# The second half of the attention and half of the mixture joined into common units, with silu built from tanh

### What does this kernel compute?

```python
def _L1_attn_ref(hidden_states, qk_w, qk_b, v_w, v_b, hash_a):
    ...
    scores = jnp.einsum('bhqd,bhkd->bhqk', qkh, qkh) / math.sqrt(DH)
    scores = scores + _ialsh_mask(qkh, hash_a)
    probs = jax.nn.softmax(scores, axis=-1)
    ctx = jnp.einsum('bhqk,bhkd->bhqd', probs, vh)
    return ctx.transpose(0, 2, 1, 3).reshape(b, l, d)

def _L1_ffn_ref(hidden_states, Wg, Wu, Wd):
    x = hidden_states.reshape(-1, H)
    def expert_step(acc, w):
        wg, wu, wd = w
        h = jax.nn.silu(x @ wg) * (x @ wu)
        return (acc + h @ wd, None)
    acc, _ = jax.lax.scan(expert_step, jnp.zeros_like(x), (Wg, Wu, Wd))
    return acc.reshape(B, S, H)

x = _layernorm(x + _L1_attn_ref(x, ...), axis=-1)
x = _layernorm(x + _L1_ffn_ref(x, ...), axis=-1)
```

### What does the change do?

The second batch's 64 units and the first 61 of the 64 steps of chunks 0 and 1 become 64 joint units. A joint unit issues the four scores of the next unit together (after all exponentials of the unit before), then this unit's values, then the add, gate and up matmuls of a feed step, which begins at the fourth unit. Scores now have two pairs of PSUM banks, exponentials three buffers; gate and up have one bank each, and the transposes (24 units have one) go through the gate's bank, with gate and up in the other order there. In these units silu(x) is not one activation but a tanh on ScalarE and two products on VectorE. The side work of the groups and of the feed's norms is dealt out to single units. The remaining 67 steps run as before, with silu. Seven experts' weights are split ahead of the joint units, where it was four.

```diff
...
+    JOINT_SLOTS = 2
+    JOINT_EXB = 3
+    BEGIN = 3
+    JOINT_STEPS = UPB - BEGIN
...
-    slot = lambda n: pb[:, 2 * (n % SLOTS):2 * (n % SLOTS) + 2, :]
+    pair_banks = lambda i: pb[:, 2 * i:2 * i + 2, :]
+    slot = lambda n: pair_banks(n % SLOTS if n < UPB * PAIRS else n % JOINT_SLOTS)
+    ex_of = lambda u: ex[:, u % EXB if u < UPB else (u - UPB) % JOINT_EXB, :, :]
     pv_bank = lambda half: pb[:, 6 + half, :]
+    joint_pv = pb[:, 6, :]
+    gate_ps, up_ps = following.joint_gate, following.joint_up
+    side_ps = gate_ps
...
+    def exponential(act, u, pair):
+        n = u * PAIRS + pair
+        act.wait_ge(s_ready, 2 * (n + 1))
+        if pair == 0 and u == UPB:
+            act.wait_ge(pv_done, UPB)
...
+        elif pair == 0 and u >= UPB + JOINT_EXB:
+            act.wait_ge(pv_done, u - JOINT_EXB + 1)
+        nc.scalar.activation(ex_of(u)[:, 2 * pair:2 * pair + 2, :], slot(n), ACT.Exp).then_inc(exp_done, 1)
...
+    def joint_scalar(act):
+        for w in range(UPB):
+            n = w - BEGIN - 1
+            for pair in range(PAIRS):
+                exponential(act, UPB + w, pair)
+            if n >= 0:
+                following.tanh_of(act, n, n % HC, gate_ps)
...
+            if n >= 1:
+                following.high(act, n - 1, (n - 1) % HC)
+        following.tanh_of(act, JOINT_STEPS - 1, (JOINT_STEPS - 1) % HC, gate_ps)
+        following.high(act, JOINT_STEPS - 2, (JOINT_STEPS - 2) % HC)
...
+    def joint_vector(dve):
+        following.norm_in_stats(dve, 0)
+        following.norm_in(dve, 0)
+        following.copy_x(dve, 0, side_ps)
+        following.high_x(dve, 0)
+        following.low_x(dve, 0)
+        split(dve, E - 1)
+        for w in range(UPB):
+            n = w - BEGIN - 1
+            G, at = HG + w // UPG, w % UPG
+            if n >= 0:
+                following.gated_product(dve, n, n % HC, gate_ps, up_ps)
+            if at == 0 and w > 0:
+                take_out(dve, G - 1, 1, side_ps)
+            if at == GT:
+                take_out(dve, G, 0, side_ps)
...
+            if G < NG - 1 and at in (12, 13):
+                pr.take_k(dve, G + 1, at - 12, side_ps)
...
+            if at == UPG - 1:
+                take_pv(dve, G, 1, joint_pv)
+            if n >= 1:
+                following.low(dve, n - 1, (n - 1) % HC)
+            if G < NG - 1:
+                first = 4 if G == HG else 2
+                if first <= at < first + pr.PARTS:
+                    pr.prepare_part(dve, G + 1, at - first)
...
+        following.gated_product(dve, JOINT_STEPS - 1, (JOINT_STEPS - 1) % HC, gate_ps, up_ps)
+        following.low(dve, JOINT_STEPS - 2, (JOINT_STEPS - 2) % HC)
+        following.high_x(dve, 2)
+        following.low_x(dve, 2)
...
+    def joint_tensor(pe):
+        def next_scores(u):
+            pe.wait_ge(exp_done, u * PAIRS)
+            for pair in range(PAIRS):
+                scores(pe, u, pair)
+
+        def joint_values(u):
+            G, half, kt = of_unit(u)
+            pe.wait_ge(exp_done, (u + 1) * PAIRS)
+            if u == UPB:
+                pe.wait_ge(kT_ready, HALVES * (G + 1))
+            elif kt == 0:
+                pe.wait_ge(oT_ready, HALVES * G + half)
+            values(pe, u, joint_pv)
+
+        def turn_side(w):
+
+            G, at = HG + w // UPG, w % UPG
+            if w > BEGIN:
+                pe.wait_ge(following.gated, w - BEGIN)
+            if w == 2:
+                pe.wait_ge(o_ready, HALVES * HG)
+                following.turn_x(pe, 0, side_ps)
...
+            elif at == 0 and w > 0:
+                turn_out(pe, G - 1, 1, side_ps)
+            elif at == GT:
+                turn_out(pe, G, 0, side_ps)
...
+                pr.turn_k(pe, G + 1, at - 12, side_ps)
+            else:
+                return False
+            return True
...
+        next_scores(UPB)
+        for w in range(UPB):
+            n = w - BEGIN
+            if w < UPB - 1:
+                next_scores(UPB + w + 1)
+            joint_values(UPB + w)
+            turned = turn_side(w)
+            if n >= following.LAG:
+                following.joint_add(pe, n - following.LAG)
+            if n < 0:
+                continue
+            if turned:
+                if n >= 1:
+                    pe.wait_ge(following.h_ready, n)
+                following.up(pe, n, up_ps)
+                side_used(w)
+                following.gate(pe, n, gate_ps)
+            else:
+                if n >= 1:
+                    pe.wait_ge(following.gated, n)
+                following.gate(pe, n, gate_ps)
+                if n >= 1:
+                    pe.wait_ge(following.h_ready, n)
+                following.up(pe, n, up_ps)
+        pe.wait_ge(exp_done, B * UPB * PAIRS)
...
-    sum_ps = lambda c: pb[:, 4 + c % 2, :]
+    sum_ps = lambda c: pb[:, 7 if c < CPB else 4 + c % 2, :]
...
+    def tanh_of(act, n, k, ps):
+
+        act.wait_ge(gate_ready, n + 1)
+        wait(act, h_ready, n - 1)
+        nc.scalar.activation(silu[:, k % 2, :], ps, ACT.Tanh, scale=0.5 / W_SCALE).then_inc(silu_ready, 1)
...
+    def gated_product(dve, n, k, gate_ps, up_ps):
+        dve.wait_ge(silu_ready, n + 1)
+        nc.vector.scalar_tensor_tensor(out=silu[:, k % 2, :], in0=silu[:, k % 2, :], scalar=1.0, in1=gate_ps,
+                                       op0=ALU.add, op1=ALU.mult).then_inc(gated, 1)
+        dve.wait_ge(up_ready, n + 1)
+        dve.wait_ge(gated, n + 1)
+        wait(dve, hl_ready, n - 1)
+        nc.vector.scalar_tensor_tensor(out=h32[:, k % 2, :], in0=up_ps, scalar=0.5 / W_SCALE ** 2, in1=silu[:, k % 2, :],
+                                       op0=ALU.mult, op1=ALU.mult).then_inc(h_ready, 1)
...
+    def joint_add(pe, n):
+        if n == 0:
+            pe.wait_ge(eye_ready, 2)
+        if n % STEPS == 0:
+            begin(pe, n // STEPS, None)
+        add(pe, n // STEPS, n % STEPS // HC, n % HC, n)
+        if n % STEPS == STEPS - 1:
+            end(pe, n // STEPS)
...
-        m.silu, m.h32 = (idle[:, i * 2 * CH:(i + 1) * 2 * CH].rearrange("p (a n) -> p a n", a=2) for i in (1, 2))
-        m.sums = idle[:, 6 * CH:7 * CH]
+        m.silu, m.h32 = m.ex[:, 3, 0:2, :], m.ex[:, 3, 2:4, :]
...
```

More of the change, by code:

```diff
@@ L1471, in prepare, with prepare_part @@
                     g.calm[:, 0:1] if G < HG else DH ** -0.5)
+    def prepare_part(dve, G, i):
+        go = chain(dve, prep_step, steps)
+        flat = scaled[:, :, :, :].rearrange("p t h d -> p (t h) d")
+        if i == 0:
+            dve.wait_ge(k_turned, 2 * G)
+            nc.vector.tensor_copy(va[:, G % 2, :, :, 0:DH].rearrange("p t h d -> p (t h) d"), one_group(g.v, G))
+            nc.vector.tensor_copy(side_rows(ks, 1, 1), one_group(g.kbit, G))
+            nc.vector.tensor_copy(side_rows(qs, 1, 1), one_group(g.qbit, G))
+        if i == 1:
+            nc.vector.tensor_scalar(flat, one_group(g.q, G), DH ** -0.5, None, ALU.mult)
+            nc.vector.tensor_copy(side_rows(qs, 2, 1).bitcast(F32R), one_group(g.lift, G))
+            go(nc.vector.tensor_copy(side_rows(ks, 4, DH).bitcast(F32R), one_group(g.q, G)))
+        if i == 2:
+            nc.vector.tensor_copy(side_rows(ks, 4 + DH, DH), side_rows(ks, 4, DH))
+            nc.vector.tensor_tensor(side_rows(ks, 4 + 2 * DH, DH), one_group(g.q, G), side_rows(ks, 4, DH), ALU.subtract)
+        if i == 3:
+            nc.vector.tensor_tensor(side_rows(qs, 3, 1), one_group(g.lift, G), side_rows(qs, 2, 1), ALU.subtract)
+            go(nc.vector.tensor_copy(side_rows(qs, 4, DH).bitcast(F32R), flat))
+        if i == 4:
+            nc.vector.tensor_tensor(side_rows(qs, 4 + DH, DH), flat, side_rows(qs, 4, DH), ALU.subtract)
+            nc.vector.tensor_copy(side_rows(qs, 4 + 2 * DH, DH), side_rows(qs, 4, DH)).then_inc(prep_ready, 1)
     def take_q(dve, G, half, ps):
@@ L1733, in gpsimd @@
         pj.hash_root(pool, 1)
+    def exponential(act, u, pair):
[3 more added lines that the diff above has]
+            act.wait_ge(pv_done, UPB)
+        elif pair == 0 and u < UPB and u >= EXB:
+            act.wait_ge(pv_done, u - EXB + 1)
+        elif pair == 0 and u >= UPB + JOINT_EXB:
+            act.wait_ge(pv_done, u - JOINT_EXB + 1)
+        nc.scalar.activation(ex_of(u)[:, 2 * pair:2 * pair + 2, :], slot(n), ACT.Exp).then_inc(exp_done, 1)
     def scalar(act):
-        for u in range(B * UPB):
-            G, half, kt = of_unit(u)
+        for u in range(UPB):
             for pair in range(PAIRS):
[L1739 to L1743, removed]
+                exponential(act, u, pair)
             if u == 1:
@@ L1821, in second_half @@
                 pj.bits_last(dve, 1)
-        for G in range(NG):
+            if 2 * G + 1 < E - 1:
+                split(dve, 2 * G + 1)
+        for G in range(HG):
             first_half(G)
             second_half(G)
[L1826 to L1835, removed]
+        take_pv(dve, HG - 1, 1, pv_bank(1))
@@ new lines, in vector @@
+        take_out(dve, HG - 1, 1, pv_bank(1))
+        rescued.vector(dve)
```

(307 more changed lines are left out.)

199 lines of the change are left out of this document (95 added, 104 removed).

### What does the profiler show before the change?

The page is one execution under the profiler, slowest core; times in us unless marked ns, Lnnn a source line. Parts: engine busy times, 40 slices in busy tenths (PEclk is TensorE's granted clock), DMA queues, the critical chain, the costliest instruction groups (busy, mean ns, idle before and its releaser), DMA issues.

```text
span 852.1 us, 15264 instructions
## 1 busy us (share of the span) xinstructions
PE 761.5 (89%) x5339; PEld 387.5 (45%) x5339; DVE 532.5 (62%) x1147; ACT 608.9 (71%) x957; POOL 65.1 (8%) x79
## 2 busy tenths in 40 slices
PE   5687868999999988998986889889999999999996
PEld 2365655777776664222222222223444444444442
DVE  3777876777888874444454032334767777776775
ACT  5644436788988866999996999998565565565553
POOL 2432320100001000000000000000000000000000
PEclk9878987999999998999998999999999999999998
DMA  7100000000000002101110110000000000000000
GB/s 236 52 1 1 0 8 1 2 2 2 2 2 2 2 1 75 38 1 38 38 38 3 38 37 2 2 1 1 0 1 1 0 13 1 0 13 1 0 13 13
DMA packets 18107, 14.49 MB, mean 17 GB/s; under 512 B 1093, under 2 KB 14840, under 8 KB 18040
## 3 DMA queue, kind: packets, MB, share of 16 engines
q1 hardware_dynamic: 18040, 13.60, 5.3%
HBM read 12.55 MB, written 1.05 MB: 16 GB/s over the span
## 4 chain that ended last, share of the span: by engine, by line
PE 37%; ACT 14%; issue 8%; DVE 3%; POOL 0%; POOLq 0%; DVEq 0%; ACTq 0%
PE pb L2217 16%; ACT ex_scores L1743 13%; PE pb L2203 7%; PE pb L1881 6%; PE pb L1855 4%; PE pb L1483 2%; PE pb L1839 1%; PE pb L1374 1%; DVE fd_stats L2037 0%; PE pb L2069 0%; DVE fd_hl L2150 0%; DVE moe L2047 0%; ACT ex_scores L2119 0%; DVE w1l L1772 0%; DVE ex_scores L2157 0%
## 5 line engine op out<-in xcount | busy, mean ns | idle before, releaser
L1743 ACT ACTIVATE ex_scores<-pb 128x1024 f32<-128x1024 f32 x256 | 239.2, 1060 | 21.0 <-PE pb L1855 18.9
L2119 ACT ACTIVATE ex_scores<-pb 128x512 f32<-128x512 f32 x128 | 76.5, 597 | 101.5 <-PE pb L2217 101.5
L1881 PE MATMUL pb<-ex_scores,va 128*32 128x512 f32 x1024 | 139.3, 618 | 0.4 <-ACT ex_scores L1743 0.4
L2157 DVE SCALAR_TENSOR_TENSOR ex_scores<-pb,ex_scores 128x512 f32<-128x512 f32 x128 | 88.5, 691 | 70.6 <-PE pb L2217 54.9
L949 ACT ACTIVATE h<-pb,cols 128x512 f32<-128x512 f32 x128 | 89.7, 701 | 36.0 <-issue 17.3
L967 DVE TENSOR_TENSOR hl<-h,hh 128x512 f16<-128x512 f32 x128 | 87.5, 706 | 31.4 <-ACT hh L950 30.4
L2217 PE MATMUL pb<-xh,w1h 128*128 128x512 f16 x256 | 97.0, 379 | 0.7 <-DVE ex_scores L2157 0.7
L2217 PE MATMUL pb<-xl,w1h 128*128 128x512 f16 x256 | 97.0, 379 | 0.0
L2217 PE MATMUL pb<-xh,w1l 128*128 128x512 f16 x256 | 97.0, 379 | 0.0
L924 PE MATMUL pb<-w0h,hh 128*128 128x128 f16 x512 | 91.2, 224 | 2.3 <-DVE hl L967 2.2
L1855 PE MATMUL pb<-qT,kT 32*128 32x512 f32 x512 | 66.8, 511 | 29.3 <-ACT ex_scores L1743 21.5
(11 more groups left out here) (266 smaller groups left out, 1081.9 us busy)
## 6 DMA issues: line engine op xcount, KB each, us to landing
raw<-in_L_ffn_w_dram SPq DMA_DIRECT2D x16, 256.0 KB, 6.1
at_raw<-in_L_ffn_Wg_dram SPq DMA_DIRECT2D x8, 256.0 KB, 2.7
at_raw<-in_L_ffn_Wu_dram SPq DMA_DIRECT2D x8, 256.0 KB, 3.0
at_raw<-in_L_ffn_Wd_dram SPq DMA_DIRECT2D x8, 256.0 KB, 3.8
x<-in_L_attn_x_dram SPq DMA_DIRECT2D x4, 256.0 KB, 3.3
out_dram<-moe SPq DMA_DIRECT2D x4, 256.0 KB, 2.3
w_v<-in_L_attn_W_value_dram SPq DMA_DIRECT2D x1, 256.0 KB, 3.9
w_k<-in_L_attn_W_key_dram SPq DMA_DIRECT2D x1, 256.0 KB, 4.0
```

The lines of the kernel that those rows point to most:

```text
L1743: nc.scalar.activation(ex[:, u % EXB, 2 * pair:2 * pair + 2, :], slot(n), ACT.Exp).then_inc(exp_done, 1)
L1881: last = nc.tensor.matmul(pv_bank(half)[h * AUG:(h + 1) * AUG, :], va[:, G % 2, kt, h, :], ex[:, u % EXB, h, :], start=(kt == 0), stop=(kt ...
L2157: nc.vector.scalar_tensor_tensor(out=h32[:, k % 2, :], in0=up_ps(k), scalar=1.0 / W_SCALE, in1=silu[:, k % 2, :], op0=ALU.mult, op1=ALU.mu ...
```

### How fast was the old version?

| what | value |
|---|---|
| device time, median of 3 (lowest to highest) | 851.15 us (847.97 to 853.43) |
| profiled execution: its own time, its span | 853.61 us, 852.1 us |
| busy: TensorE, ScalarE, VectorE | 761.5, 608.9, 532.5 us |
| mean granted clock of TensorE | 0.957 |
| first batch's attention, from and to | 329.6 to 456 us |
| second batch's attention (first score matmul to last values) | 462.7 to 588.7 us |
| feed, its 128 steps and the end | 588.7 to 852.1 us |
| one exponential (128x1024), mean of 256 | 1060 ns |
| silu and cast of a step on ScalarE, mean of 128 each | 597 and 622 ns |
| product and difference of a step on VectorE, mean of 128 each | 691 and 681 ns |

### What was expected?

TensorE was to bound the joint units at 3.38 us: 206 us, transposes 12, units ahead 9, clock 3, together 230 against 243 us apart; 13 us gained, plus 2, less 4, giving 840 us, 80% range 828 to 856.

### Did it help?

Change in run time: -1.6%.

The changed kernel takes 836.96 us (median of 4 runs, 835.49 to 838.71) against 850.15 us for the kernel before on the same chip; the ratio is 0.984 (95% interval 0.980 to 0.988). The forecast was 840 us, 828 to 856.

What follows compares the result with a forecast made beforehand.

Steps and rivals of the forecast that it cites:

- the forecast's sum: Joined stretch 230 us against 243 us apart: 13 us gained, 2 us more at chunk boundaries, 4 us off for waits.
- TensorE sets the pace, ScalarE close behind: In a joint unit TensorE needs 0.44 + 1.00 + 1.94 = 3.38 us, ScalarE about 3.05 us.
- ScalarE's 3.05 us: ScalarE's work in a joint unit: about 1.85 us of exponentials plus 0.6 us and 0.6 us.
- The extra product hides: VectorE's three operations of 0.69 us, 2.1 us, plus side work under 0.8 us fit within TensorE's 3.38 us a unit.
- The strongest way to the other side: Hand-over among TensorE, ScalarE and VectorE leaves TensorE 0.4 us of wait a unit, 24 us in all; about 864 us.
- The joint steps: The 61 joined units with a feed step, at 3.38 us of TensorE each: 206 us.
- 12 us of transposes: In the joint units, 21 transposes of 0.59 us on TensorE, no longer hidden: 12 us.
- The 4 us taken off the gain: Allowance of 4 us for waits at the single gate bank and the transposes.
- The units ahead of the first step: Three units before the first joined feed step, with the norm of chunk 0: 9 us.
- the forecast's 3 us for the low clock: Clock at 0.71 for 16 us after the batch boundary, now on TensorE's path: about 3 us.
- Two chunk boundaries of the feed give 2 us more: Two chunk boundaries of the feed add 2 us to the 13 us gained by joining.

### Why was the prediction right?

The main cause of the gain: the second batch's attention, paced by ScalarE's exponentials, and the feed, paced by TensorE, now run in one unit that TensorE paces, at 3.48 us where a unit and a step apart cost 126 / 64 + 1.94 = 3.91 us. The joined stretch is 11.6 us shorter in the profiled pair (233.8 us, not 245.4) and what follows it 0.7 us longer, so the change is worth 10.9 us of the span; the forecast's sum had 11 us (13 and 2, less 4), and the medians differ by 13.2 us. The other 4.0 us of the profiled pair's 14.9 lie ahead of the changed stretch and go with a clock of 0.87 against 0.83 between 40 and 160 us. Two executions that both had 0.83 there differ by 10.1 us.

- "TensorE sets the pace, ScalarE close behind": right on the pace. The forecast had 3.38 us a unit for TensorE, the trace 3.48 us. Shown by runs: with 0.31 us more ScalarE work a unit the unit stayed at 3.48 us and the kernel took 836.0 us; with two matmuls less a unit on TensorE it took 813.3 us, 23.7 us less. ScalarE's 3.05 us were too high: the sum added 0.6 us each for tanh and cast, whose starts lie only 0.50 and 0.52 us ahead of the next one's, and the shortest round seen, in the run with two matmuls less, is 2.89 us.
- "The extra product hides": right but for 1.6 us. Without it, and with the gate's bank free sooner, the kernel took 837.1 us, and the joined stretch 232.2 instead of 233.8 us; about 1 us of the difference lies at the transposes, 0.6 us in the second joint step.
- The strongest way to the other side, 0.4 us of waits a unit in the hand-over among the engines: it did not come. From 490 to 690 us TensorE is busy 200 of 200 us, and plain units are 3.48 us apart with no wait marked in them.
- The joint steps, forecast at 61 x 3.38 = 206 us and 12 us of transposes, together 218 us, took 221.2 us. The term that was too small is the unit: 0.1 us is missing ahead of the scores, which start 0.31 us after the last full-height matmul, where that matmul starts 0.215 us after its forerunner. Over 61 units this is 6 us; the first three steps, which have no add, give 2 us back. The 4 us taken off the gain for waits at the gate's bank and the transposes covered this by luck: such waits came to 1.6 us.
- The units ahead of the first step, forecast at 9 us, took 12.6 us, with the forecast's 3 us for the low clock in it. The sum counted three; four pass, since the scores of the next unit always go first. They are also 2.55 to 2.85 us apart, not 1.85: with scores that wait for all exponentials of the unit before, scores and exponentials alternate where no feed step fills the time. Part of it is the lower clock, at which a unit's scores take 0.80 us instead of 0.50.
- "Two chunk boundaries of the feed give 2 us more": net 0.4 us. Apart, the 61 steps with their start and the border inside them took 119.4 us, 1.1 us more than 61 x 1.94; what follows the joint units took 0.7 us longer than before the change. The trace does not show why.
- Transposes: 23 joint units have one (the description of the change says 24), 22 of them with a feed step (the forecast had 21). They cost 0.49 us and not 0.59; with about 1 us of waits beside them the term of 12 us was right.

What the forecast left unsaid is the condition of the whole change. With silu as one activation the joined kernel took 957.4 us in one run, 120 us more, because a joint unit then has two table loads of 1.28 us on ScalarE and lasts 5.68 us there. Tanh costs none: between 474 and 690 us the changed kernel has not one load. The Trainium skill's "ScalarE: Activation LUTs", section "Table sets: the hidden batching unit", lists tanh in the set of exp; the trace agrees.

### What carries over to other kernels?

Two successive stages whose limits lie on different engines can be joined; add up each engine's time in the joint unit from the starts of its instructions, not from their durations, and the largest sum is an estimate of the new pace (here 3.38 us against 3.48 measured). Make sure first that the functions of both stages run on ScalarE without a table load in between, rewriting one of them if need be. When two profiled executions are compared, align them at the border of the changed stage: here 4 of 15 us belonged to code that was the same.

### What did the runs show of the hardware?

- Going from full-height matmuls to the scores of 32 rows costs about 0.1 us: the scores start 0.31 us after the last matmul of the feed, which starts 0.215 us after its forerunner, and the four transposes take 0.59 us ahead of scores (before) but 0.49 us ahead of the feed's add (after). The Trainium skill's "TensorEngine Tiling (Array Packing)", section "Key Properties", says that a change of the tiling mode drains TensorE; the gap of about 0.1 us fits that, but no run tells a drain from another cause at the same place.
- A table load of 1.28 us costs little beside its own time: with silu put back as one activation the exponentials end at 545.74 us, the load starts at 545.76 and the silu at 547.05, 1.31 us after that end. Against the shortest round without loads, 2.89 us, the 5.68 us of this unit make about 1.4 us a load (an estimate), since neighbouring activations then no longer overlap. The Trainium skill's "ScalarE: Activation LUTs", section "What ACT_TABLE_LOAD costs", has about 1283 ns for the load, which agrees, and about 2.66 us for a switch, with a drain; there the measurement decides, 1.3 to 1.4 us.
- TensorE's granted clock averages 0.80 in the first 16 us of the joint units, so that part of them runs at the lower of its two levels; ahead of them TensorE stood idle for 3.8 us after the transposes of the first batch's last output. The forecast's 3 us for it agree with an estimate from this window, 16 x (1 - 0.80) = 3.2 us; no run measured it apart.
